# Scratch rows in one run each, sum rows by column groups, and a new order of the first batch

### What is the reference?

```python
x = x + L0_xattn(layernorm(x), ctx)   # 16 heads of 8; window of 128 keys; softmax
x = x + L0_ffn(layernorm(x))          # 8-bit rows, ternary w1, w2; depthwise conv of 3; silu
x = x + L1_xattn(layernorm(x), ctx)   # 16 heads of 64; scores not normalized, no softmax
x = x + L1_ffn(layernorm(x))          # 16 experts, 4 chosen for a token, and a shared one
```

### What was edited?

The reads of `Q` and `K` from scratch are given as one flat run for each partition (8 heads of 256 or 320 bf16 values) in place of 8 pieces. The sum rows' matmuls take 32 columns of `csum` as weights in place of 128, and four groups of heads write to four blocks of 32 rows of the output; a group's four heads follow each other. On TensorE `setup_scales` goes from between the first values to ahead of the first keys, and on VectorE `setup_weights` to ahead of the first half of the attention's output. In VectorE's first iteration the eight maxima of batch 1 are dealt out anew between the norm steps, and `front_apply(2)` goes behind `max_parts(1)`.

```diff
         def spread_queries(eng, b, slot):
...
-                        eng.dma_start(Q[at:at + 2 * D0, :, :],
-                                      qd[D0 * slot:D0 * slot + 2 * D0, HH * half:HH * half + HH, :])\
+                        eng.dma_start(Q[at:at + 2 * D0, :, :].rearrange("p h s -> p (h s)"),
+                                      qd[D0 * slot:D0 * slot + 2 * D0, HH * half:HH * half + HH, :]
+                                      .rearrange("d h s -> d (h s)"))\
                             .then_inc(sem["qk_rows"], 16)
 
         def spread_keys(eng, b, slot):
...
-                        eng.dma_start(K[at:at + 2 * D0, :, :],
-                                      kd[D0 * slot:D0 * slot + 2 * D0, HH * half:HH * half + HH, :])\
+                        eng.dma_start(K[at:at + 2 * D0, :, :].rearrange("p h s -> p (h s)"),
+                                      kd[D0 * slot:D0 * slot + 2 * D0, HH * half:HH * half + HH, :]
+                                      .rearrange("d h s -> d (h s)"))\
                             .then_inc(sem["qk_rows"], 16)
...
                 w_ = (AT, BV)[i]
-                for h in range(first, last):
-                    at = B * (H1 - 1 - h)
-                    ins = pe.matmul(SUMS[i], csum[:, at:at + P], w_[:, h, :], start=(h == 0), stop=(h == H1 - 1))
+                for k in range(first, last):
+                    g, j = k % 4, k // 4
+                    at = B * (H1 - 1 - j)
+                    ins = pe.matmul(SUMS[i][4 * B * g:4 * B * g + 4 * B, :], csum[:, at:at + 4 * B], w_[:, 4 * g + j, :],
+                                    start=(j == 0), stop=(j == H1 // 4 - 1), skip_group_check=True)
                 if last == H1:
                     ins.then_inc(s_rows, 1)
 
@@ TensorE, first_iteration
                 gram_values(0, 0)
-                have(pe, "qk_sb", 1)
-                setup_scales()
                 values(0, 1)
...
             setup_turned_keys()
+            have(pe, "qk_sb", 1)
+            setup_scales()
             first_iteration()
...
@@ VectorE
             def first_iteration():
                 setup_scales()
+                setup_weights()
                 attn_out(0, 0)
-                setup_weights()
                 attn_out(0, 1)
                 values_in(1)
                 add1(0)
                 ffn_norm(0)
+                for k in range(2):
+                    row_max(1, k)
                 norm_apply("l2", x1, 0)
+                for k in range(2, 4):
+                    row_max(1, k)
                 ffn_max(0)
                 ffn_quant(0)
-                for k in range(4):
+                for k in range(4, 6):
                     row_max(1, k)
                 front(2)
-                for k in range(4, 6):
-                    row_max(1, k)
-                front_apply(2)
                 for k in range(6, 8):
                     row_max(1, k)
                 max_parts(1)
+                front_apply(2)
                 ffn_take(0, 0)
```

### What does the profiler show before the change?

One profiled execution on the slowest core, in us unless ns is written; L12 is line 12 of the kernel. 1 busy time (PEld: TensorE's weight loads), 2 busy tenths in 40 slices (PEclk: granted clock), 3 DMA queues, 4 the chain that ended last, 5 costly groups with the idle time before them and its releaser, 6 DMA issues.

```text
span 420.1 us, 14324 instructions
## 1 busy us (share of the span) xinstructions
PE 361.5 (86%) x5508; PEld 276.3 (66%) x5508; DVE 301.7 (72%) x1031; ACT 198.4 (47%) x403; POOL 115.9 (28%) x185
## 2 busy tenths in 40 slices
PE   2868997999998999989999999999999998883496
PEld 1835785776766677767776677667676766673375
DVE  6735567868787878788787888687868786676352
ACT  5504413743484358434753476436653554362033
POOL 3502413231522160226032513332232303130205
PEclk9976998999999999999999999999999999896579
DMA  6663261131013100310041003200220000000000
GB/s 201 180 127 100 61 193 61 40 88 39 2 37 105 39 2 27 109 37 0 14 112 47 0 14 87 61 11 14 62 72 1 14 3 4 1 13 2 0 0 13
DMA packets 21852, 20.95 MB, mean 50 GB/s; under 512 B 4409, under 2 KB 19001, under 8 KB 21817
## 3 DMA queue, kind: packets, MB, share of 16 engines
q1 hardware_dynamic: 21112, 18.06, 15.3%
q10 hardware_dynamic: 704, 2.43, 2.0%
HBM read 16.09 MB, written 4.24 MB: 48 GB/s over the span
## 4 chain that ended last, share of the span: by engine, by line
PE 41%; DVE 27%; issue 19%; POOL 6%; ACT 3%; DVEq 2%; DMA 1%; SPq 0%; POOLq 0%; ACTq 0%
PE F L1043 7%; DVE l_xn_s L1300 3%; POOL l_rs_s L458 3%; PE A L832 3%; PE M L1011 2%; DVE hc L1394 2%; PE M L1012 2%; PE M L875 2%; PE M L1143 2%; PE F L1011 2%; DVE am L1411 2%; DVE hc L1398 2%; PE A L826 2%; PE F L1012 2%; DVE rden_s L1341 1%
## 5 line engine op out<-in xcount | busy, mean ns | idle before, releaser
L489 POOL TENSOR_TENSOR inter<-inter,cbs 128x256 f32<-128x256 f32 x64 | 45.1, 735 | 81.2 <-ACT cbs L651 80.4
L1325 DVE TENSOR_REDUCE mx<-A 128x4 f32<-128x384 f32 x64 | 35.3, 553 | 14.4 <-PE A L832 14.0
L1043 PE MATMUL F<-md_s,inter 128*128 128x128 f32 x288 | 44.0, 282 | 0.5 <-POOL inter L489 0.5
L1043 PEld LDWEIGHTS F<-md_s,inter 128*128 128x128 f32 x288 | 38.4, 192 | 4.8 <-POOL inter L489 2.4
L576 ACT ACTIVATE PT<-A 128x512 f32<-128x512 f32 x64 | 34.5, 591 | 10.3 <-PE A L856 10.3
L455 POOL TENSOR_TENSOR l_ve_s<-l_mv_s,eps 128x2 f32<-128x2 f32 x32 | 6.3, 198 | 110.2 <-DVE l_mv_s L1295 110.2
L644 ACT ACTIVATE ga<-M 128x256 f32<-128x256 f32 x48 | 18.4, 383 | 38.0 <-PE M L1012 38.0
L1300 DVE TENSOR_SCALAR l_xn_s<-x_s,l_mv_s,l_rs_s 128x128 f32<-128x128 f32 x64 | 25.7, 443 | 13.9 <-POOL l_rs_s L458 13.8
L1011 PE MATMUL M<-x4T,mg_s 128*128 128x256 f32 x96 | 32.8, 426 | 0.0
L469 POOL TENSOR_TENSOR rem<-qk,parts_s 128x512 f32<-128x512 f32 x8 | 9.3, 1164 | 84.7 <-ACT qk L562 84.7
L1012 PE MATMUL M<-x4T,mu_s 128*128 128x256 f32 x96 | 30.0, 395 | 0.0
(11 more groups left out here) (250 smaller groups left out, 871.5 us busy)
## 6 DMA issues: line engine op xcount, KB each, us to landing
K<-kd SPq DMA_DIRECT2D x44, 80.0 KB, 2.6
Q<-qd SPq DMA_DIRECT2D x48, 64.0 KB, 2.6
qd<-parts_s SPq DMA_DIRECT2D x24, 64.0 KB, 1.5
kd<-parts_s SPq DMA_DIRECT2D x24, 64.0 KB, 1.6
x_s<-in_x SPq DMA_DIRECT2D x8, 128.0 KB, 2.1
ctxT_s<-in_ctxT SPq DMA_DIRECT2D x8, 128.0 KB, 2.2
ctxn<-in_ctx SPq DMA_DIRECT2D x8, 128.0 KB, 2.3
ctx_all<-in_ctxT SPq DMA_DIRECT2D x1, 1024.0 KB, 6.8
```

The lines of the kernel that those rows point to most:

```text
L489: pool.tensor_tensor(inter[:, c, :], inter[:, c, :], cbs[:, c % 4, :], ALU.mult)\
L1043: last = pe.matmul(Y[:, P * t:P * t + P], inter[:, c, P * t:P * t + P], md[:, c, :], start=(c == 0 and t == 0), stop=(c == MC - 1), skip_g ...
L1325: v.tensor_reduce(mx[:, HG * hg:HG * hg + HG, t], A[(k + 1) % 2][:, 0:HG * KT] .rearrange("p (h c) -> p h c", c=KT), AX.X, ALU.max).then_i ...
```

### What were the times without the change?

| what | value |
|---|---|
| time, median of 3 runs | 421.24 us (419.87 to 423.62) |
| the profiled execution: time, and span of its records | 421.84 us, 420.1 us |
| granted TensorE clock, mean | 0.947 |
| TensorE busy | 361.5 us, 86% of the span |
| VectorE busy | 301.7 us, 72% |
| ScalarE busy | 198.4 us, 47% |
| GpSimd busy | 115.9 us, 28% |
| DMA packets | 21852, of them 4409 under 512 bytes and 19001 under 2 KB |
| chain of waits by engine | TensorE 41%, VectorE 27%, issue 19%, GpSimd 6% |

### Faster or slower?

Run time went down by 0.76%.

| what | before | after |
|---|---|---|
| time, median | 421.22 us (10 runs, 419.87 to 424.17) | 417.98 us (10 runs, 417.00 to 420.81) |
| ratio, 95% interval | 1 | 0.9924 [0.9898, 0.9951] |
| the profiled execution: time, span | 421.84 us, 420.1 us | 417.85 us, 416.0 us |
| granted TensorE clock, mean | 0.947 | 0.943 |
| DMA packets | 21852 | 21850 |

The account below looks back on a forecast made before the run. TensorE was taken to carry the chain of waits up to the end of the first batch, with VectorE the limit in its second hole after the change. 421.24 - 2.5 - 2.0 - 4.5 + 0.5 = 412.7 us, between 408 and 417.

Parts of the forecast that it names:

- 2.5 us from reads of scratch as one run each: TensorE's 3.83 us idle before the first score matmul: reading scratch as one run per partition saves 2.5 us.
- 2.0 us from the clock: Third and fourth slices, behind that idle time: a shorter pause may leave more at 2.4 GHz, 2 us saved.
- 4.5 us from the sum rows and the order of the maxima: From 54.49 to 69.15 us: shorter sums and the norm pass behind the last maxima gain 4.5 us at the transpose.
- The rounding of w1 and w2: Rounding w1 and w2 earlier on VectorE gains nothing by itself.
- 0.5 us given back: The moved norm pass delays the first scaling of the hidden rows, costing 0.5 us.

### Why was the prediction wrong?

The change made the kernel 3.2 us faster (417.98 against 421.22 us, ratio 0.9924 [0.9898, 0.9951]); 8.5 us had been forecast, with a range that ended at 417. The main cause of the gain is that the sum rows, in 32-column groups, became shorter and VectorE takes the maxima in a new order: the stretch from the first sum row to the transpose of batch 1's maxima fell from 14.66 to 10.31 us. Two of the four terms of the forecast's sum came to nothing.

- **2.5 us from reads of scratch as one run each: the step that failed.** TensorE's pause before the first scores was to shrink by 2.5 us, as the reads of `Q` and `K` would move one run in each row in place of eight pieces. The forecast took the three-dimensional form in the source for eight pieces in each row. The kernel before has 21852 DMA packets and the kernel after 21850, and TensorE's pause before the first scores was 3.83 us and then 3.91. With the rows pulled apart by 64 bytes, so that real pieces had to be read, the packets rose by 10752, seven more for each of 1536 rows: the rows had been read in one packet each all along. The page of the kernel before had it: of its packets 21817 - 19001 = 2816 lie between 2 and 8 KB, and the rows of the weights in that class are 1280 (128 rows each of `w0`, `w1`, `w2`, the four matrices of 512 KB and the three of 576 KB), which leaves the 1536 rows of scratch; with the rows pulled apart that class held the 1280 alone. The Trainium skill says in "DMA: Bandwidth & Descriptors", section "Why a DMA increments its semaphore by 16 and not by 1", that one descriptor moves one contiguous run of the last dimension. The trace agrees with it (1536 packets for 1536 rows), once the dimensions that lie end to end are counted as one.
- **The second error in the same step**: even real pieces would not have made the pause longer. With eight times as many packets for these reads it was 3.99 us, in the one trace of that kernel. TensorE waits there for the last reads to land: for the last two reads of `K` that took 5.0 us from issue (median; 4.9 before, 5.1 with the rows pulled apart). What sets this time was not tried.
- **2.0 us from the clock: a right mechanism that was never set off.** A granted clock that falls less was to follow from a shorter pause, and the pause stayed. When the pause was filled with matmuls that nobody reads, the granted clock behind it stayed at 1.00 where it had been 0.50, batch 0's transpose came 3.7 us earlier, and the last store was issued 3.4 us earlier (the kernel took 412.99 us, 0.9756 [0.9699, 0.9812] of the time before). What a pause merely shortened by 2.5 us would have given was not measured. Idle time drops the engine to 1.2 GHz and work returns it to 2.4, says the Trainium skill in "TensorE: Matmul & The Clock Gate", section "What's actually happening". The traces of the changed kernel with and without the filling agree on the fall (0.50 behind the pause, which is 1.2 GHz, and 1.00 behind the filling, which is 2.4 GHz). In the changed kernel the first two score units even ran at the low clock, which with a start 0.34 us later put batch 0's transpose back by 0.79 us. This need not belong to the change: with the sum rows changed alone, and the reads as before, the first mask matmul ran at the low clock too (0.48 us), with VectorE's order changed alone it didn't (0.32 us).
- **4.5 us from the sum rows and the order of the maxima: right**, 4.35 us measured. The sum rows went from 8.5 to 1.08 + 4 x 0.42 = 2.8 us (2.5 forecast), and VectorE became the limit: TensorE in the changed kernel waits 1.10 us for a maximum in the middle and 0.85 us before the transpose. The forecast left out one more wait: TensorE now stands idle for 1.25 us ahead of batch 1's first scores, until its last read of `K` has landed; the longer sum rows had covered that. Three further traces with both parts show the stretch at 10.51, 10.63 and 12.40 us, the last with the granted clock fallen within it. Each part alone gives less than half of the 4.35 us: the sum rows alone shorten the stretch by 1.73 us and the kernel to 0.9964 [0.9940, 0.9988], as VectorE still finishes the quantization before the first maximum; the order alone by 1.40 us and to 0.9968 [0.9949, 0.9987], as the sum rows still stand between the score units. Together they take 4.35 us in these traces of one execution each, more than 1.73 + 1.40, and the rows fit that each part removes what held the other. In the times that surplus is not shown: 0.36% and 0.32% alone, 0.76% together, with intervals of 0.2 to 0.3% to either side.
- **The rounding of w1 and w2: right that it brings nothing.** With it put back the kernel took 0.9931 [0.9904, 0.9959] of the time before, and the stretch 10.51 us. This is so although its passes on VectorE, now beside GpSimd's selects, took 7.7 us in the changed kernel (40.98 to 48.70) and 2.5 us before.
- **0.5 us given back: 0.76 us, but for another reason.** The moved norm pass was to delay the scaling of the hidden rows. It did: the pass ended at 68.42, and the scaling started 2.75 us behind the transpose of the maxima and not 1.49. But TensorE was not waiting for it: of the 0.76 us 0.61 already stood at the next transposes of the input rows, at 69.10, on a TensorE with no idle time just ahead of them. There the granted clock was 0.50, and in the matching stretch of the kernel before 0.64: four small matmuls that took 0.66 us took 1.17. Ahead of it TensorE had stood idle for 1.25, 1.10 and 0.85 us; whether that made the clock fall was not tried.

With the failed terms at nothing and the others as measured, the sum is 421.24 - 4.35 + 0.79 + 0.76 = 418.4 us, against 417.98. It puts rows of one execution each on a median, so how near it comes is in part luck.

### What carries over to other kernels?

Before a term is put on how a transfer is written, count its packets in the profile: 1536 packets of 4 or 5 KB can be told from 12288 of 512 or 640 bytes before anything is run. Where two engines hand a stretch back and forth, shorten both sides and look at the stretch itself: either side alone may show little (here 1.73 and 1.40 of 4.35 us). A pause on TensorE ahead of a dense stretch cost twice here, 3.9 us as idle time and 3.4 us or more in the clock behind it, and the second part was had back without shortening the pause.

### What did the runs show of the hardware?

- Eight times as many packets in the scratch reads, with the same bytes, cost nothing that can be seen: 0.9891 [0.9839, 0.9943] of the time before with pieces (three executions), 0.9924 [0.9898, 0.9951] without.
- Four column groups of 32 made the same sum row 3.6 times shorter (3.84 to 1.08 us, float32, 128 moving columns). Its weight loads fell alike, from 3.65 to 0.81 us, and no run tells the two apart. For three such groups the Trainium skill gives 2.38 times at 512 moving columns, in "TensorE: Matmul & The Clock Gate", section "Measured speedup vs the span model"; no run here has three groups.
- A pause of 2.79 us was followed by the low clock as well: in the kernel with the rounding put back TensorE came to its pause about 1 us later than in the changed kernel, the mask matmul still took 0.34 us at 26.85 and then 0.53 us at 27.85, and batch 0's transpose came at 33.99 us and not at 35.26.
- A VectorE pass took longer where GpSimd was at work. The norm pass over 128 x 256 took 0.60 us in the changed kernel with GpSimd idle (at 59.31), and beside GpSimd's product of 1.90 us it took 1.86 us there (at 66.56) and 2.19 us in the kernel before (at 65.97). So the norm pass within TensorE's wait of 2.42 us for the last maxima was one of the long ones. No run moves GpSimd's product away, so that it is the cause isn't shown.
